# One clamp a step in the first top-k search, weight loads behind the first x, idle matmuls ahead of the first transposes

**Trace summary.** The page is one execution under the profiler, slowest core; times in us unless marked ns, Lnnn a source line. Parts: engine busy times, 40 slices in busy tenths (PEclk is TensorE's granted clock), DMA queues, the critical chain, the costliest instruction groups (busy, mean ns, idle before and its releaser), DMA issues.

```text
span 1698.7 us, 22501 instructions
## 1 busy us (share of the span) xinstructions
PE 1615.8 (95%) x8268; PEld 1354.3 (80%) x8268; DVE 1159.3 (68%) x2524; ACT 856.8 (50%) x1623; POOL 158.0 (9%) x89
## 2 busy tenths in 40 slices
PE   1869999999999999999999999999999999999998
PEld 1758888888788888888778888888878888888887
DVE  6767877767785887776774887776675666665421
ACT  4546666654835455553743555554572445444240
POOL 5511312214040000000000000000000000000000
PEclk9999999999999999999999999999999999999999
DMA  9803525536566232324355232134344331332453
GB/s 373 303 32 124 186 80 180 186 135 251 197 217 236 79 120 101 110 105 157 149 198 221 84 125 114 61 124 149 149 165 186 145 125 50 125 123 85 164 198 124
DMA packets 63853, 256.32 MB, mean 151 GB/s; under 512 B 4352, under 2 KB 4480, under 8 KB 60800
## 3 DMA queue, kind: packets, MB, share of 16 engines
q1 hardware_dynamic: 63456, 254.56, 40.7%
q10 hardware_dynamic: 288, 0.33, 0.1%
HBM read 200.34 MB, written 54.53 MB: 150 GB/s over the span
## 4 chain that ended last, share of the span: by engine, by line
PE 86%; DVE 9%; ACT 3%; issue 1%; DVEq 1%; DMA 0%; SPq 0%; ACTq 0%
PE bank L1118 25%; PE bank L1120 24%; PE bank L1119 24%; PE bank L1212 6%; DVE tb L803 3%; PE bank L1238 1%; PE bank L1280 1%; PE bank L1275 1%; PE bank L1142 1%; PE bank L1276 1%; DVE prob L971 1%; PE bank L1160 1%; ACT prob L679 1%; PE bank L1164 1%; PE bank L1161 1%
## 5 line engine op out<-in xcount | busy, mean ns | idle before, releaser
L1118 PE MATMUL bank<-xT,w 128*128 128x512 f32 x704 | 280.5, 398 | 0.5 <-POOL w L514 0.5
L679 ACT ACTIVATE prob<-bank,nbias 128x512 f32<-128x512 f32 x256 | 176.6, 690 | 201.0 <-DVE nbias L968 201.0
L1120 PE MATMUL bank<-xT,w 128*128 128x512 f32 x704 | 274.8, 390 | 0.0
L1119 PE MATMUL bank<-xT,w 128*128 128x512 f32 x704 | 274.5, 390 | 0.0
L1118 PE MATMUL bank<-act,w 128*128 128x512 f32 (+1 forms) x576 | 217.6, 378 | 0.8 <-DVE act L932 0.8
L1120 PE MATMUL bank<-act,w 128*128 128x512 f32 (+1 forms) x576 | 211.0, 366 | 0.0
L1119 PE MATMUL bank<-act,w 128*128 128x512 f32 (+1 forms) x576 | 210.7, 366 | 0.0
L979 DVE TENSOR_TENSOR probT<-bank,probT 128x512 fp32r<-128x512 f32 x256 | 158.4, 681 | 24.9 <-ACT probT L689 24.8
L962 DVE TENSOR_REDUCE rowmax<-bank 128x1 f32<-128x512 f32 x256 | 174.5, 682 | 0.2 <-issue 0.2
L1120 PEld LDWEIGHTS bank<-xT,w 128*128 128x128 f32 x704 | 132.5, 188 | 27.8
L1118 PEld LDWEIGHTS bank<-xT,w 128*128 128x128 f32 x704 | 132.4, 188 | 25.9 <-POOL w L514 0.9
(11 more groups left out here) (136 smaller groups left out, 3040.4 us busy)
## 6 DMA issues: line engine op xcount, KB each, us to landing
w<-split_weights SPq DMA_DIRECT2D x152, 1024.0 KB, 5.3
split_weights<-w SPq DMA_DIRECT2D x40, 1024.0 KB, 6.1
wraw<-weights_in SPq DMA_DIRECT2D x48, 512.0 KB, 4.2
adaw<-ada_w_in SPq DMA_DIRECT2D x4, 1536.0 KB, 15.4
split_weights<-xT SPq DMA_DIRECT2D x6, 1024.0 KB, 7.7
xr<-x_in SPq DMA_DIRECT2D x4, 1024.0 KB, 6.6
out<-x SPq DMA_DIRECT2D x4, 1024.0 KB, 4.4
adj<-x_in SPq DMA_DIRECT2D x3, 1024.0 KB, 6.9
```

Source lines behind the costliest of these rows:

```text
L679: nc.scalar.activation(prob[:, i, :], bank[i][:, :], ACT.Exp, bias=nbias[:, i:i + 1], scale=SCALE, accum_out=rowsum[:, i:i + 1]).then_inc( ...
L1118: pe.matmul(dst, w_hi_ap, x_hi_ap, start=first, stop=False)
L1119: pe.matmul(dst, w_hi_ap, x_lo_ap, start=False, stop=False)
L1120: return pe.matmul(dst, w_lo_ap, x_hi_ap, start=False, stop=last)
```

**Timings so far.**

| What | Value |
|---|---|
| time, median of 3 | 1700.54 us |
| profiled execution: its own time / its span | 1700.58 / 1698.7 us |
| granted TensorE clock, every stretch looked at | 1.00 |
| TensorE busy, share of the span | 95% |
| first matmul of a V tile (L1160) starts | 113.90 us |
| one search step in steady state: the counts of two neighbouring steps (L803) start at | 60.52 and 62.68 us |
| count on VectorE in such a step (L803), and the read of its sum | 1.28 + 0.09 us |
| count on ScalarE in such a step (L584), and the read of its sum | 1.15 + 0.19 us |
| 16 transposes of one head later on (L1212), from 154.55 us | 1.97 us |
| mask added to x (L888) ends | 104.71 us |

**Task.**

```python
# x: (4, 512, 512); s: (4, 512, 1); cond: (4, 512)
# part 1: a mask, one for each of the 4 sequences
adj = s * cond[:, None, :] * softmax(x, axis=-1) / sqrt(512)
adj[:, diag, diag] = -inf
mask = 1.0 at the 5120 largest of the 512*512 entries of adj, else 0.0
x = x + mask
# part 2: x = x + block(x, cond)
shift1, scale1, gate1, shift2, scale2, gate2 = split(cond @ ada_w + ada_b)   # 6 * 512
x1 = layernorm(x) * (1 + scale1) + shift1
q, k, v = x1 @ qkv_w + qkv_b                  # 16 heads of 128
y = x + gate1 * (softmax(q @ k.T / sqrt(128)) @ v @ out_w + out_b)
x2 = layernorm(y) * (1 + scale2) + shift2
block = y + gate2 * (gelu(x2 @ ffn_w1 + ffn_b1) @ ffn_w2 + ffn_b2)
```

**Change tried.** For sequence 0 alone, a step of the search is done by another arithmetic. The column weights of the two counting matmuls are 2^17 and -2^16 in place of 1 and -0.5, and a third matmul, of a constant, puts the threshold into the same sum; so the sum is far above or far below zero, and one instruction, max with a lower bound and min with an upper bound, gives the next candidate. VectorE makes the two bounds, one column each, right behind its count. The keys are shared 992 to 1056 in place of 1024 to 1024. The weight, modulation and second x loads are issued once the last quarter of the first x has landed. Before the first transposes TensorE runs 17 matmuls of 128x512 whose result nothing reads, from the moment that the mask has been added. GpSimd writes three more constants at the start.

```diff
+BIG = float(1 << (LEVEL + 1))
+FIRST_V, FIRST_S = 992, 1056
+SHORT = P * FIRST_S // 2 - KTOP + 0.5
+CONSTS = 6
...
+def is_t0(t):
+
+    return isinstance(t, int) and t == 0
+
+
+def count_split(t):
+
+    return FIRST_V if is_t0(t) else NCOUNT
...
+        big = new("big", [P, P], BF16)
+        minus_half_big = new("minus_half_big", [P, P], BF16)
+        offset = new("offset", [P, 1], F16)
...
             for i in range(NT):
                 sp.dma_start(rank[:, i * T:(i + 1) * T], x_seq[0][:, i * T:(i + 1) * T]).then_inc(x0_in[i], 16)
+            sp.wait_ge(x0_in[NT - 1], 16)
             load_raw(0, 2)
...
+            nc.gpsimd.memset(big[:, :], BIG).then_inc(consts_ready, 1)
+            nc.gpsimd.memset(minus_half_big[:, :], -BIG / 2).then_inc(consts_ready, 1)
+            nc.gpsimd.memset(offset[:, :], float(SHORT // P))
+            pool.drain()
+            nc.gpsimd.memset(offset[0:1, :], SHORT - SHORT // P * (P - 1)).then_inc(consts_ready, 1)
...
-                src = keys16[:, NCOUNT:, 1] if step < LEVEL else low[:, NCOUNT:]
+                at = count_split(t)
+                src = keys16[:, at:, 1] if step < LEVEL else low[:, at:]
                 act_e.wait_ge(cand_ready, t * (STEPS + 1) + (step + 1))
                 with nc.allow_low_precision(reason=EXACT):
-                    nc.scalar.activation(passed_s[:, :], src, ACT.Sign, bias=cand[:, :], scale=-1.0,
+                    nc.scalar.activation(passed_s[:, :2 * NCOUNT - at], src, ACT.Sign, bias=cand[:, :], scale=-1.0,
                                          accum_out=cnt_s[:, :]).then_inc(counted_s, 1)
...
-            act_e.wait_ge(consts_ready, 3)
+            act_e.wait_ge(consts_ready, CONSTS)
...
-                src = keys16[:, :NCOUNT, 1] if step < LEVEL else low[:, :NCOUNT]
+                end = count_split(t)
+                src = keys16[:, :end, 1] if step < LEVEL else low[:, :end]
                 with nc.allow_low_precision(reason=EXACT):
-                    V.tensor_scalar(passed_v, src, cand[:, :], None, op0=ALU.is_ge, op1=ALU.add,
+                    V.tensor_scalar(passed_v[:, :end], src, cand[:, :], None, op0=ALU.is_ge, op1=ALU.add,
                                     accum_out=cnt_v[:, :]).then_inc(counted_v, 1)
+                if is_t0(t):
+                    far = TOP_BIT / (1 << step % LEVEL) / 2
+                    V.tensor_scalar(bounds[:, 0:1], cand[:, :], -far, None, ALU.add)
+                    V.tensor_scalar(bounds[:, 1:2], cand[:, :], far, None, ALU.add)
+                    dve.drain()
...
                 bit = TOP_BIT / (1 << step % LEVEL)
-                V.tensor_scalar(step_up[:, :], total(step)[:, 0:1], float(KTOP - P * NCOUNT // 2) - 0.5, bit,
-                                ALU.is_gt, ALU.mult)
-                dve.drain()
-                move = V.tensor_scalar(cand[:, :], cand[:, :], step_up[:, :], -bit / 2, ALU.add, ALU.add)
+                if is_t0(t):
+                    move = V.tensor_scalar(cand[:, :], total(step)[:, 0:1], bounds[:, 0:1], bounds[:, 1:2],
+                                           ALU.max, ALU.min)
+                else:
+                    V.tensor_scalar(step_up[:, :], total(step)[:, 0:1], float(KTOP - P * NCOUNT // 2) - 0.5, bit,
+                                    ALU.is_gt, ALU.mult)
+                    dve.drain()
+                    move = V.tensor_scalar(cand[:, :], cand[:, :], step_up[:, :], -bit / 2, ALU.add, ALU.add)
...
             def take_total(t, step):
+                if is_t0(t) and step:
+                    pe.wait_ge(cand_ready, step + 1)
+                weight_v, weight_s = (big, minus_half_big) if is_t0(t) else (ones, minus_half)
+                if is_t0(t):
+                    pe.matmul(total(step)[:, 0:1], big[:, :], offset[:, :], start=True, stop=False)
                 pe.wait_ge(counted_v, t * STEPS + (step + 1))
                 pe.wait_ge(counted_s, t * STEPS + (step + 1))
-                pe.matmul(total(step)[:, 0:1], ones[:, :], cnt_v[:, :], start=True, stop=False)
-                pe.matmul(total(step)[:, 0:1], minus_half[:, :], cnt_s[:, :], start=False, stop=True)\
+                pe.matmul(total(step)[:, 0:1], weight_v[:, :], cnt_v[:, :], start=not is_t0(t), stop=False)
+                pe.matmul(total(step)[:, 0:1], weight_s[:, :], cnt_s[:, :], start=False, stop=True)\
                     .then_inc(total_ready, 1)
...
             take_ranks(0)
+            pe.wait_ge(w_ready, 1)
+            pe.wait_ge(xm_ready, 1)
+            for i in range(17):
+                pe.matmul(bank[7][:, :], w[:, 0, 0, 0:P], w[:, 0, 0, 0:T], start=True, stop=True)
             transpose_z(0)
```

More of the change, by code:

```diff
@@ L220, in block_kernel @@
         passed_v = tb[:, :].bitcast(BF16)
-        passed_s = new("passed_s", [P, NCOUNT], BF16)
+        passed_s = new("passed_s", [P, FIRST_S], BF16)
         small = new("small", [P, NCOLS], F32)
@@ L244, in block_kernel @@
         step_up = new("step_up", [P, 1], F32)
+        bounds = new("bounds", [P, 2], F32)
+        big = new("big", [P, P], BF16)
+        minus_half_big = new("minus_half_big", [P, P], BF16)
+        offset = new("offset", [P, 1], F16)
         cnt_v = new("cnt_v", [P, 1], F16)
@@ L1363, in _ @@
             pe.sem_inc(y2_done, Y2_CREDIT)
-            pe.wait_ge(consts_ready, 3)
+            pe.wait_ge(consts_ready, CONSTS)
             c0 = COLS["cond"][0]
```

**Effect.** Run time stayed within half a per cent, down by 0.44%.

The changed kernel takes 1692.91 us (median of 6 runs, 1691.86 to 1694.98) against 1700.47 us for the kernel before (6 runs, 1699.61 to 1701.47). The ratio is 0.9956 with a 95% interval of 0.9946 to 0.9966: 7.6 us or 0.44% faster. The profiled execution took 1692.08 us, its span is 1690.1 us.

A forecast was written before the change was run, and what follows sets the result against it. Up to the first V matmul at 113.90 us one chain was taken to bound the kernel, afterwards TensorE. Loads 2.3, search 2.1 + 4.6 and transposes 1.0 sum to 10.0 us: 1690.5 us, range 1687.5 to 1694.5.

The forecast's parts named there:

- the first eight: First 8 steps of the first search: each falls from 2.16 to 1.90 us by one clamp and fewer columns, 2.1 us together.
- the other 24 steps: Search steps beside the modulation: TensorE becomes the limit at about 1.97 us a step, 24 times 0.19, 4.6 us gained.
- The loads: Row maxima at the start: with x alone its pieces land about as fast as VectorE takes them, 2.3 us gained.
- the 7.1 of the prediction: Time in us near which the row maxima were to end, four times 0.69 from 4.27, instead of 9.47.
- The idle matmuls: Before the first transposes: they bring TensorE to full rate, first eviction up to 1.5 us earlier; 1.0 us taken.
- this risk: Before the first transposes: seventeen idle matmuls, begun slow, may run beyond 109.82 us and hold the first transposes up.

**Why the prediction was right in its direction and range, and too large in its gain.**

The prediction was 1690.5 us, with 1687.5 to 1694.5 as its range; the time is 1692.91 us. Faster was right, but 10.0 us were forecast and 7.6 came.

**The main cause is the shorter step of the first search.** With the old search put back and all else of the change kept, the kernel took 1699.16 us in place of 1692.91, and was 1.8 us faster than the kernel before measured beside it: the search carries 5.8 to 6.3 of the 7.6 us. A step of the search fell from 2.16 to 1.96 us, and 32 times 0.20 is 6.4 us. With the keys shared evenly and the clamp kept the step was 1.99 us, so 0.03 us of the 0.20 are the 32 fewer columns and 0.17 the clamp. All of it lies on the one chain that runs before the first V matmul, and this is why it shows in the end.

**The step was put at 1.90 us for the first eight; that was mis-sized.** The prediction took the 0.23 us between the starts of the comparison and the move as saved whole. But the clamp takes 0.28 us where the comparison took 0.16 and the move 0.21. From the start of the comparison to the next count it was 0.56 us, from the start of the clamp it is 0.40, and the saving is 0.16 to 0.17 us. These eight steps gave 1.6 us and not 2.1.

**In the other 24 steps the size was right and the reason wrong, so the size was luck.** The prediction made TensorE the limit there, where it also computes the modulation, at about 1.97 us. The step is 1.96 us, and TensorE is indeed without idle time. But with a quarter of the modulation left out, TensorE idled 0.46 us a step (0.24 before the change) and the step stayed at 1.96 us; and the first eight steps, with no modulation, take 1.96 us too. The chain of VectorE's count, the two counting matmuls and the clamp sets the step; TensorE is done with the modulation just in time. A full engine isn't yet the limiting one.

**The loads gave 1.2 to 1.5 us, not 2.3.** The change issues the weight, modulation and second x loads only when the first x has landed. The direction is shown: without this wait the last row maximum ends at 9.58 us, with it at 8.01 to 8.26 in five traces, and in the kernel before at 9.47. The step that failed is that the pieces of x, alone on the queues, land as fast as VectorE takes them: the second came 0.85 us after VectorE was free. They were not alone either, since the row of cond is loaded beside them. With that load behind x the last maximum ended at 7.62 us in the one trace there is. The other 0.5 us to the 7.1 of the prediction stay open; it wasn't tried what sets the pace of the pieces then.

**The idle matmuls (17, whose result nothing reads, ahead of the first transposes) gave 0.7 us in the changed kernel's own trace and 0.2 us on average, not 1.0.** They do what was said: the sixteen transposes behind them took 1.91 us in every trace, and 3.65 us with them left out. But the same 17 matmuls lasted between 5.74 and 6.98 us over six traces, one each of six kernels that differ little, while normalised tiles were there to be transposed some 5 us after they began. From the start of the normalisation to the first V matmul it took 3.84 to 5.07 us with them, 4.49 on average (4.00, 4.67, 3.84, 4.53, 5.07, 4.83), against 4.68 and 4.74 without them. The prediction named this risk and priced it too low: in the worst trace the idle matmuls cost 0.3 to 0.4 us. Fewer of them weren't tried. The kernel with them left out took 1694.94 us, 2.0 us above the changed one, but in its trace 2.2 us lie in the search, where nothing was edited, so this doesn't price them. The Trainium skill ("TensorE: Matmul & The Clock Gate", "What's actually happening") says that an idle array runs at 1.2 GHz and a busy one at 2.4 GHz, and that the number of slow matmuls at the start differs between runs of one kernel. The traces fit the first, with 3.67 us for sixteen transposes after 14.24 us of an idle TensorE and 1.91 us behind the idle matmuls; for the second they have 5.74 to 6.98 us for the same 17, though between kernels and not between runs of one. The profile's granted clock reads 1.00 in these stretches, so the level has to be read from the durations.

**What the prediction did not see: GpSimd.** An earlier search meets GpSimd's weight splits at other points. Building the keys' low halves, in the middle of the search, includes an addition over 128x2048 on VectorE. In that place it took 2.29 us in the kernel before, in the changed kernel's own trace and with the old search put back, 2.96 in three variants and 4.27 in one. With GpSimd held back for that stretch it took 2.29 with nothing of GpSimd beside it. Over the five traces with the new search and GpSimd not held, the excess is 0, 1.98, 0.67, 0.67 and 0.67, on average 0.8 us. That the changed kernel loses as much on an average execution is an estimate from its variants: its own one trace shows no loss, and with GpSimd held the median was only 0.3 us lower (1692.62 against 1692.91), which the spread of the runs covers.

**The sum with measured terms** is 1.3 from the loads, 6.4 from the steps, 0.3 because one pause of VectorE in the search is 0.22 us long instead of 0.53, 0.2 from the transposes, and 0.8 lost to GpSimd: 7.4 us, against 7.6 between the medians. With an estimate among its terms, and single traces for the others, the sum may agree this well by luck. The profiled pair alone would say 8.6, for it has the addition undisturbed on both sides, faster idle matmuls than most, and in the kernel before one stretch at a granted clock of 0.83 (1223 to 1233 us) worth 1.4 us. Against that the changed kernel's lead of 8.88 us at the first V matmul had fallen to 7.54 us by then, some of it in a stall told of below. The stretch at a lower clock comes and goes with no tie to the change: two of the variants have it, at 0.86 to 0.87, and four and the changed kernel don't.

**What to carry to other kernels.**

Where one chain runs alone at the start, each step taken off it comes out at the end, and the price of a fused instruction is its own duration: count what the clamp costs, not only the gap that it closes. Filler work ahead of a deadline has to be judged over several traces: here it gave 0.2 us on average and cost 0.3 to 0.4 in the worst. When an edit moves the time of one engine's work against another's, take several traces: a collision that comes and goes moves single traces by up to 2 us, more than two of the three terms of this change were worth.

**What the runs showed of the hardware that was not expected.**

VectorE and GpSimd block each other. The addition of the search over 128x2048, 2.29 us alone, took 4.27 us where it began beside a weight split of GpSimd (at 51.17 us, with the split ending at 53.29): it ended 2.15 us after the split, as if it had hardly run beside it. The other side waits too: a GpSimd split that takes 2.35 us elsewhere took 4.27 and 4.28 us in three variants where it began beside this addition. The Trainium skill ("SBUF — State Buffer", "Who interferes with whom") says that an instruction of VectorE with two inputs in SBUF and one of GpSimd that reads SBUF contend for a shared pair of ports, and that one of them waits for the other whole; the traces agree, to within the 0.14 us by which 2.15 falls short of 2.29.

Very small instructions are hit as well. The timeline of the changed kernel, in the second layernorm of the first sequence:

```profile
409.62 2.40 POOL L538 TENSOR_TENSOR w<-wraw,w 128x1024 fp32r<-128x1024 f32 x1 [7.59 <-ACT w L647]
...
409.82 2.23 DVE L938 TENSOR_SCALAR var<-meanvar 128x2 f32<-128x2 f32 x1
...
412.08 0.20 ACT L626 ACTIVATE std<-var 128x2 f32<-128x2 f32 x1 [2.54 <-DVE var L938]
```

This addition over 128x2 took 0.17 us in the first layernorm (there over 128x4). Here it takes 2.23 us and ends with GpSimd's split (412.05 and 412.02 us). In the kernel before, the split began at 418.01 us and another small instruction of this chain was caught, for 1.87 us (418.55 to 420.42 us). The lead of the changed kernel fell from 8.39 us (transposes at 405.96 against 414.35) to 7.70 us (413.87 against 421.57) over this layernorm; that the stall is the whole of this difference was not tried.
